# GpSimd multiplies x, down and hidden pieces by the inverse scales, in an eight-core attention and FP4 feed-forward kernel

### What does this kernel compute?

```python
def fp4_quant_dequant(x):
    shape = x.shape
    xb = x.reshape(shape[:-1] + (shape[-1] // BLOCK, BLOCK))
    scale = jnp.max(jnp.abs(xb), axis=-1, keepdims=True) / 6.0
    scale = jnp.maximum(scale, jnp.float32(1e-12))
    xn = xb / scale
    idx = jnp.searchsorted(_MID, jnp.abs(xn))
    q = _GRID[idx] * jnp.sign(xn) * scale
    return q.reshape(shape)
...
    gate = fp4_linear(x, w_gate)
    y = fp4_linear(x, w_up)
    h = jax.nn.silu(gate) * y
    return fp4_linear(h, w_down)
...
    scores = jnp.einsum('bhqd,bhkd->bhqk', q, k) * scale
    scores = jnp.where(causal, scores, jnp.finfo(scores.dtype).min)
    attn = jax.nn.softmax(scores, axis=-1)
    out = jnp.einsum('bhqk,bhkd->bhqd', attn, v)
```

### What was edited?

The four parts of the change: for the x, down and hidden pieces, VectorE's product with the inverse scales goes to GpSimd (a small product of the scales with a constant and then the large one), and ScalarE waits for GpSimd; the gate pieces stay as they were. The constant mask rows of the first two slots are loaded once near the start, for all columns, and slot 3 finds them in slot 0; the loads of the last two groups of heads are issued by ScalarE. The sums go directly from the attention tile to the compact tile. The constants of the planner are other ones, with entries of their own for casts, rests, late loads and GpSimd's products. The core of the diff:

```diff
-FIRST = {("scale", "gate"): 0.171, ("scale", "x"): 0.375, ("scale", "down"): 2.929, ("scale", "h"): 4.203,
...
-WEIGHT = 250
-
-PACE = (0, 0.294, 0.765, 0.896)
-
-LEAD = 0.67
-
-DOWN_AFTER = 0
+SHRINK_KINDS = ("h", "down", "x")
...
+FIRST = {("scale", "gate"): 0.532, ("scale", "x"): 0.411, ("scale", "down"): 1.101, ("scale", "h"): 6.967,
...
+         "weigh": 2.133, "proj": (2.165, 1.657), "mul": 7.351, "cast": 0.591, ("rest", "k"): 8.447,
+         ("rest", "q"): 8.849, "shrink": 6.336}
+WEIGHT = 200
+
+PACE = (0, 0.596, 0.639, 0.944)
+
+LEAD = 0.653
+
+DOWN_AFTER = 1
...
-LOADS = 2 * (len(STACK) + 1)
+LOADS = 2 * len(STACK)
 SLOTS = 3
+EARLY_EXTRAS = 2
+
+
+def loads_of(hg):
+
+    return LOADS + 2 * (EARLY_EXTRAS <= hg < SLOTS)
...
+SHRUNK_ON_POOL = [q for q in QUANT if q[0] in SHRINK_KINDS]
...
+        def extra_rows(hg, keys, cols):
+
+            slot = ks[hg] if keys else qs[hg]
+            dst = slot[PRODUCTS:ALL_ROWS if keys else MASK_ROWS, :, cols]
+            src = (kxscr if keys else qxscr)[:, cols]
+            return dst, src.unsqueeze(1).broadcast_to([src.shape[0], HG, src.shape[1]])
...
+            sp.wait_ge(extra_stored, 2 * 16)
+            for hg in range(EARLY_EXTRAS):
+                for keys in range(2):
+                    sp.dma_start(*extra_rows(hg, keys, slice(0, SEQ if keys else OWN))).then_inc(extras_loaded, 16)
+
...
-                sp.dma_start(sscr[b], att_of(b)[HEAD::VW]).then_inc(sums_stored[b], 16)
-                sp.wait_ge(sums_stored[b], 16)
-                sp.dma_start(compact[:, b, :], sscr[b].rearrange("h (q i) -> (h q) i", i=HG * GROUP // P)
-                             ).then_inc(sums_loaded[b], 16)
+                sp.dma_start(compact[:, b, :], att_of(b)[HEAD::VW]).then_inc(sums_loaded[b], 16)
...
-                elif name[0] == "load":
-                    load_slot(*name[1:])
+                elif name[0] == "load" and name[1] < 2:
+                    load_slot(sp, *name[1:])
...
-                act.wait_ge(scaled_ready, n + 1)
+                if q in SHRUNK_ON_POOL:
+                    act.wait_ge(shrunk_ready, SHRUNK_ON_POOL.index(q) + 1)
+                else:
+                    act.wait_ge(scaled_ready, len([p for p in QUANT[:n] if p not in SHRUNK_ON_POOL]) + 1)
...
+                elif kind == "load" and name[1] >= 2:
+                    load_slot(act, *name[1:])
...
+            def shrink(q):
+
+                rows, _ = quant_rows(q)
+                n, done = QUANT_NO[q], SHRUNK_ON_POOL.index(q)
+                b = rows.shape[1] // FP4_BLOCK
+                blocks = rows.rearrange("p (n b) -> p n b", b=FP4_BLOCK)
+                pool.wait_ge(inv_ready, done + 1)
+                nc.gpsimd.tensor_scalar(inv[:, n % 2, 0:b], inv[:, n % 2, 0:b], -FP4_DOWN, 1.0, ALU.mult, ALU.mult
+                                        ).then_inc(inv_scaled, 1)
+                pool.wait_ge(inv_scaled, done + 1)
+                nc.gpsimd.tensor_tensor(blocks, blocks, inv[:, n % 2, 0:b].unsqueeze(2).broadcast_to([P, b, FP4_BLOCK]),
+                                        ALU.mult).then_inc(shrunk_ready, 1)
...
-                link(nc.vector.reciprocal(inv[:, 0:b], nscale[:, n % 2, 0:b]))
-                nc.vector.scalar_tensor_tensor(out=blocks, in0=blocks, scalar=-FP4_DOWN,
-                                               in1=inv[:, 0:b].unsqueeze(2).broadcast_to([P, b, FP4_BLOCK]),
-                                               op0=ALU.mult, op1=ALU.mult).then_inc(scaled_ready, 1)
+                flipped = nc.vector.reciprocal(inv[:, n % 2, 0:b], nscale[:, n % 2, 0:b])
+                if q in SHRUNK_ON_POOL:
+                    flipped.then_inc(inv_ready, 1)
+                else:
+                    link(flipped)
+                    nc.vector.scalar_tensor_tensor(out=blocks, in0=blocks, scalar=-FP4_DOWN,
+                                                   in1=inv[:, n % 2, 0:b].unsqueeze(2).broadcast_to([P, b, FP4_BLOCK]),
+                                                   op0=ALU.mult, op1=ALU.mult).then_inc(scaled_ready, 1)
```

More of the change, by code:

```diff
@@ L125 @@
 POOL_KINDS = ("h", "down", "x", "gate")
-FIRST = {("scale", "gate"): 0.171, ("scale", "x"): 0.375, ("scale", "down"): 2.929, ("scale", "h"): 4.203,
[L129 to L132, removed]
-WEIGHT = 250
-PACE = (0, 0.294, 0.765, 0.896)
-LEAD = 0.67
-DOWN_AFTER = 0
+SHRINK_KINDS = ("h", "down", "x")
+FIRST = {("scale", "gate"): 0.532, ("scale", "x"): 0.411, ("scale", "down"): 1.101, ("scale", "h"): 6.967,
+         "mag": 6.355, "round": 5.257, "norm": 1.849, "weights": 0.113, "take": 1.899, "xq": 0.075, "gu": 0.776,
+         "silu": 2.173, "hid": 2.937, "h": 1.036, "down": 2.202, "add": 2.512, "tile": 1.357, "reduce": 0.755,
+         "score": 1.229, "load": 2.406, "x": 0.776, "kq": 1.492, "v": 2.513, "turn": 2.393, "exp": 2.814,
+         "weigh": 2.133, "proj": (2.165, 1.657), "mul": 7.351, "cast": 0.591, ("rest", "k"): 8.447,
[4 more added lines that the diff above has]
+DOWN_AFTER = 1
 GU_COLS = tuple((c, min(DIM, INNER - c)) for c in range(0, INNER, DIM))
@@ L250, in make_plan @@
                     deps.append(("store", name, g - 2, PARTS - 1))
-                add(f"cast{p}", ("cast", name, g, p), "act", 2 * w * act_col + 100, *deps, first=0.6)
-                add(f"rest{p}", ("rest", name, g, p), "pool", 2 * w * pool_col + 100, ("cast", name, g, p), first=0.6)
+                add(f"cast{p}", ("cast", name, g, p), "act", 2 * w * 1.0 + 100, *deps, first=FIRST["cast"])
+                add(f"rest{p}", ("rest", name, g, p), "pool", 2 * w * 2.1 + 100, ("cast", name, g, p),
+                    first=FIRST["rest", name])
         for p in range(PARTS):
@@ L257, in make_plan @@
         if g % 2:
-            for n in range(LOADS):
+            for n in range(loads_of(0)):
                 add("load", ("load", 0, g // 2, n), "sp", 700.0, ("store", "k", g, PARTS - 1),
@@ L273, in make_plan @@
             deps.append(("hid", q[1], *GU_COLS[-1]))
-        ns = dve_ns(w, 2) + 7 * w / FP4_BLOCK + 300
+        on_pool = q in SHRUNK_ON_POOL
+        ns = dve_ns(w, 1 if on_pool else 2) + 7 * w / FP4_BLOCK + 300
         add("scale", ("scale", q), "dve", ns, *deps, first=FIRST["scale", q[0]])
-        add("mag", ("mag", q), "act", act_ns(w), ("scale", q), first=FIRST["mag"])
+        if on_pool:
+            add("shrink", ("shrink", q), "pool", w * pool_col + 300, ("scale", q), first=FIRST["shrink"])
+        add("mag", ("mag", q), "act", act_ns(w), ("shrink" if on_pool else "scale", q), first=FIRST["mag"])
         deps = [("h1", q[1] - 2)] if q[0] == "h" and q[1] >= 2 else []
@@ L279, in make_plan @@
             add("round", ("round", q), "dve", dve_ns(w, 2) + 150, ("mag", q), first=FIRST["round"])
-            add("mul", ("mul", q), "pool", w * pool_col + 100, ("round", q), *deps, first=0.5)
+            add("mul", ("mul", q), "pool", w * pool_col + 100, ("round", q), *deps, first=FIRST["mul"])
         else:
@@ L334, in make_plan @@
                 deps = [[name for _, name in scores_at if BLOCKS[name[1]][0] == hg - SLOTS][-1]]
-            for n in range(LOADS if hg else 0):
-                add("load", ("load", hg, ALL, n), "sp", 700.0, *deps, lag=3500.0, first=1.5)
+            for n in range(loads_of(hg) if hg else 0):
+                add("load" if hg == 1 else "late_load", ("load", hg, ALL, n), "sp" if hg == 1 else "act", 450.0, *deps,
+                    lag=15000.0, first=FIRST["load"])
         for t in tiles_of(qb):
@@ L342, in make_plan @@
             add("tile", ("tile", b, *t), "pe", heads * keys * pe_col + 10 + 60 * heads * diagonal,
-                ("load", hg, ALL if hg else qb, LOADS - 1), late, ("consts",), *behind, first=FIRST["tile"])
+                ("load", hg, ALL if hg else qb, loads_of(hg) - 1), late, ("consts",), *behind, first=FIRST["tile"])
             add("reduce", ("reduce", b, *t), "dve", heads * keys * dve_col + 65, ("tile", b, *t), first=FIRST["reduce"],
@@ L373, in make_plan @@
         if b < LAST:
-            add("sums", ("sums", b), "sp", 2 * 700.0, ("take_acc", b), lag=4500.0)
+            add("sums", ("sums", b), "sp", 700.0, ("take_acc", b), lag=2500.0)
             add("recip", ("recip", b), "dve", 180.0, ("sums", b), first=2.0)
@@ L466, in program @@
     qxscr = nc.dram_tensor("q_extra", [PAIRS, OWN], BF16).ap()
-    sscr = nc.dram_tensor("sums", [len(BLOCKS), HG, GROUP], F32).ap()
     rscr = nc.dram_tensor("recips", [len(BLOCKS), HG, GROUP], F32).ap()
@@ L571, in program @@
         mean, std, var, rstd, nmr = (sb(name, [P, PAIRS * SHARE]) for name in ("mean", "std", "var", "rstd", "nmr"))
-        amax, inv = (sb(name, [P, PIECE // FP4_BLOCK]) for name in ("amax", "inv"))
-        nscale = sb("nscale", [P, 2, PIECE // FP4_BLOCK])
+        amax = sb("amax", [P, PIECE // FP4_BLOCK])
+        inv, nscale = (sb(name, [P, 2, PIECE // FP4_BLOCK]) for name in ("inv", "nscale"))
         top = sb("top", [P, QT, HG, OWN * SHARE // GROUP])
@@ L586, in program @@
```

(52 more changed lines are left out.)

### Where does the old version spend its time?

The page is one execution under the profiler, slowest core; times in us unless marked ns, Lnnn a source line. Parts: engine busy times, 40 slices in busy tenths (PEclk is TensorE's granted clock), DMA queues, the critical chain, the costliest instruction groups (busy, mean ns, idle before and its releaser), DMA issues. The chain is left out here.

```text
span 427.6 us, 6536 instructions; the slowest of 8 cores (421.0 to 427.6 us)
## 1 busy us (share of the span) xinstructions
PE 376.7 (88%) x2348; PEld 205.8 (48%) x2348; DVE 317.1 (74%) x585; ACT 227.4 (53%) x337; POOL 77.2 (18%) x84
## 2 busy tenths in 40 slices
PE   0698872988997998999969999999999999999997
PEld 0364661762342332456633334333445856676675
DVE  3689999559899999999578899988987640181154
ACT  2348542520550367677547675756475586766520
POOL 4037875000000021210320100211001030011010
PEclk9999995795698699999969999999999999999999
DMA  7966492892000000399610000000000000000011
GB/s 196 304 198 185 154 202 63 159 171 39 2 2 2 1 3 25 61 160 146 110 44 3 25 2 3 2 3 25 2 4 27 5 26 2 0 2 1 28 37 63
DMA packets 20430, 26.58 MB, mean 62 GB/s; under 512 B 4023, under 2 KB 16263, under 8 KB 19823
## 3 DMA queue, kind: packets, MB, share of 16 engines
q1 hardware_dynamic: 20191, 26.03, 26.8%
q0 software_dynamic: 64, 0.06, 0.2%
q10 hardware_dynamic: 144, 0.07, 0.1%
HBM read 20.23 MB, written 5.94 MB: 61 GB/s over the span
## 5 line engine op out<-in xcount | busy, mean ns | idle before, releaser
L1140 ACT ACTIVATE early<-banks 128x1024 f32<-128x1024 f32 (+3 forms) x192 | 146.1, 813 | 109.1 <-PE banks L962 107.9
L1375 DVE TENSOR_REDUCE top<-banks 128x1 f32<-128x512 f32 (+1 forms) x288 | 177.7, 682 | 20.0 <-PE banks L929 14.2
L929 PE MATMUL banks<-slot 104*128 104x512 bf16 (+1 forms) x240 | 83.3, 398 | 12.9 <-DVE top L1375 7.0
L962 PE MATMUL banks<-slot 107*128 107x512 bf16 (+3 forms) x288 | 74.7, 337 | 1.7 <-ACT early L1140 1.2
L978 PE MATMUL banks<-early,vs 128*32 128x512 f32 (+3 forms) x768 | 72.7, 497 | 0.6 <-ACT early L1140 0.6
L929 PEld LDWEIGHTS banks<-slot 104*128 104x128 bf16 x240 | 22.0, 101 | 58.2 <-issue 47.9
L962 PEld LDWEIGHTS banks<-slot 107*128 107x128 bf16 x288 | 26.4, 100 | 32.1 <-ACT early L1140 16.9
L895 PE MATMUL banks<-wguT,xqT 128*128 128x256 f32 (+1 forms) x192 | 39.3, 362 | 0.1
L895 PEld LDWEIGHTS banks<-wguT,xqT 128*128 128x128 f32 x192 | 34.6, 190 | 4.0 <-ACT xqT L1096 0.3
L978 PEld LDWEIGHTS banks<-early,vs 128*32 128x32 f32 x768 | 19.9, 110 | 32.7 <-issue 27.4
L965 PE MATMUL banks<-identb,futureb 128*128 128x128 bf16 x128 | 28.2, 223 | 0.0
(11 more groups left out here) (124 smaller groups left out, 447.9 us busy)
## 6 DMA issues: line engine op xcount, KB each, us to landing
slot<-k_parts SPq DMA_DIRECT2D x3, 768.0 KB
early<-recips SPq DMA_DIRECT2D x7, 256.0 KB
k_parts<-early SPq DMA_DIRECT2D x6, 256.0 KB, 3.3
k_parts<-hT SPq DMA_DIRECT2D x6, 256.0 KB, 4.4
slot<-k_parts SPq DMA_DIRECT2D x3, 512.0 KB
slot<-in_w_gu SPq DMA_DIRECT2D x1, 1408.0 KB, 12.8
slot<-k_parts SPq DMA_DIRECT2D x5, 256.0 KB
x_own<-in_x_own SPq DMA_DIRECT2D x4, 256.0 KB, 7.8
```

Source lines behind the costliest of these rows:

```text
L929: mm = nc.tensor.matmul(bank[:, h * keys:(h + 1) * keys], qs[s][0:MASK_ROWS, h0 + h, j * P:(j + 1) * P], ks[s][0:MASK_ROWS, h0 + h, first: ...
L962: mm = nc.tensor.matmul(bank[:, side, 0:width], ks[s][0:ALL_ROWS, h, k0:k0 + P], qs[s][0:ALL_ROWS, h, q0:q0 + width], start=True, stop=True)
L1140: nc.scalar.activation(prob[:, n % PROB_SLOTS, :, 0:width], score_slot(n)[:, :, 0:width], ACT.Exp, scale=HEAD ** -0.5).then_inc(probs_read ...
L1375: nc.vector.tensor_reduce(top[:, j % QT, h0:h0 + heads, c:c + 1], job_bank(job)[:, 0:heads * keys].rearrange("p (h c) -> p h c", h=heads), ...
```

### What were the times without the change?

| what | before |
| --- | --- |
| time, median of 3 runs | 429.56 us (428.59 to 430.27) |
| the profiled execution: time, span of its slowest core | 429.41 us, 427.6 us |
| spans of the 8 cores | 421.0 to 427.6 us |
| TensorE (PE) busy | 376.7 us, 88% |
| VectorE (DVE) busy | 317.1 us, 74% |
| ScalarE (ACT) busy | 227.4 us, 53% |
| GpSimd (POOL) busy | 77.2 us, 18% |
| mean granted TensorE clock, slowest core | 0.944 of full speed |

### What was expected?

TensorE was taken to bound the kernel at the end and VectorE before that. From 429.6 us, 4 us for VectorE's relief and 2 us for the hole came off, giving 423.6 us; predicted 423.5 us, range 415 to 431.

### What happened to the run time?

The edit cost 2.6% of the run time.

The changed kernel takes 440.43 us (median of 4 runs, 439.64 to 441.97), the kernel before 429.59 us beside it. The ratio is 1.0259 (95% interval 1.0222 to 1.0295): slower by 10.8 us. All times and ratios here are those of fast runs: in some executions, whatever the kernel, the cores of one die show a lower granted clock and the time is some per cent longer, and these are left out.

What follows compares the result with a forecast made beforehand.

Steps and rivals of the forecast that it cites:

- 4 us for VectorE's relief: Inverse-scale products leave VectorE (11.5 us); about half falls where VectorE sets the pace, 107 to 240 us: 4 us won.
- 2 us for a hole in TensorE's work near 64 us: From 64 to 75 us: mask rows loaded earlier for the first score tile and a reordered store chain give 2 us.
- the sums' direct path is off the end: The sums' direct transfer to the compact tile was held to lie off the kernel's end; no gain or loss given.
- The step on the late loads: Late loads add 14 issues to ScalarE, some 6 us, on an engine busy little over half of the span.
- The way named to the other side: Fourteen GpSimd pieces stall VectorE's two-input operations beyond the 11.5 us saved; hole's tail and reordered plan add: 433 us; slower 0.17.

### Why was the prediction wrong?

The forecast was 423.5 us, faster, by a sum of 4 us for VectorE's relief and 2 us for a hole in TensorE's work near 64 us (429.6 - 4 - 2 is 423.6). The change measured 440.4 against 429.6 us.

**The main cause was a step that the prediction dismissed in half a sentence:** "the sums' direct path is off the end". The sums of the exponentials of each block of heads and queries go to a compact tile by a small transfer, and VectorE inverts them there. The planner, which fixes the order of work on each engine, was given 3.2 us for this path instead of 5.9 us, along with other priorities, and so placed the reciprocal of block 1's sums after 5 pieces of VectorE's work behind the issue of the sums' 8 KB instead of after 19. The 8 KB need 19.7 us to land, as the bulk loads for the last two groups of heads are in flight. VectorE works in order and stands 16.1 us at that reciprocal, and TensorE 14.0 us behind it, where VectorE stood 5.6 us before. Shown both ways: with only this reciprocal (and what hangs on it) moved later in the changed kernel, VectorE's wait is 4.2 us and the time 431.5 us, ratio 1.0065 to the kernel before instead of 1.0259; with only the reciprocal moved as early in the kernel before, the wait is 18.2 us and the time 440.8 us, ratio 1.0264. I read the profile as shares of load and asked which engine is full. The question that decided was which wait stands in VectorE's queue ahead of its reductions; the 5.6 us wait for `compact<-sums` was in the waits of the kernel before and named exactly this place.

**The step on the late loads looked at the wrong cost.** It counted the issues, some 6 us of ScalarE's time, and found them harmless. That held: with the loads back on SyncE the time was 440.4 us, the same. But the loads matter as traffic, from whichever queue, and they did so before the change too: the sums' transfer took 21.35 us with the loads on its own queue and 19.74 us with them on ScalarE's, and on either it landed within 0.25 us of the load issued last. The Trainium skill, "DMA: Bandwidth & Descriptors", section "Issuing engines are not separate DMA queues", says that transfers started by different engines end up on the same 16 DMA engines and interleave there; the two traces, 21.35 and 19.74 us, agree with that.

**The 4 us for VectorE's relief were mis-sized: it was 0.6 us in the order of the kernel before.** With GpSimd's products as the only change the kernel took 429.3 against 430.0 us (ratio 0.9985, interval 0.9972 to 0.9997). From 160 to 240 us VectorE had 4.2 us less work, and TensorE's busy time there went from 72.28 to 72.50 us. A VectorE that is busy 85% of a stretch (68.13 of 80 us) was taken for what sets its pace, though TensorE was busy 90% of it. Of VectorE's 9.4 us of relief over the span, 5.5 us became waits for ScalarE's magnitudes (3.5 to 9.0 us), since each piece now comes back to it from GpSimd and ScalarE. In the changed order, which spaces the steps otherwise, the same products are worth about 4 us: with them back on VectorE the changed kernel took 444.4 us, ratio 1.0357 instead of 1.0259, and VectorE was busy 8.6 us more. The relief itself was put at 11.5 us, and the whole change brought VectorE 4.8 us (317.1 to 312.3 us), as the new order cost it 3.8 us again. So the size depends on the order, and I had worked it out from the order before, where it was wrong.

**The 2 us for the hole near 64 us did not come.** The wait of the first score tile (a product of the pass that finds each row's maximum) for its mask rows (3.7 us) is gone, but in the new order this tile stands behind TensorE's transposes of the gate weights, which wait 15.2 us for the quantised weights and begin at 74.99 us, 74.49 us before. TensorE works 0.01 us instead of 2.50 from 64 to 75 us. The end of the hole is set by the quantisation of the gates, whose last product on GpSimd ends at 74.9 us instead of 72.1; 0.9 us of that is an added product that GpSimd has in hand when the last gate piece is rounded. In the kernel before, the transposes waited for VectorE's reductions of the first tiles instead. Loading the mask rows early was not run alone.

**The way named to the other side had the wrong main mechanism.** It had VectorE's two-input operations stand while GpSimd multiplies, with a time of 433 us. Beside the added products the second rounding step of a hidden piece went from 892 to 1011 ns, 0.95 us for eight, and the products never made a kernel slower. Two-input operations did get slower in the changed kernel: the product with the inverse scales of a 768-column gate piece went from 1228 to 1818 ns. But it takes 1816 ns with the added products back on VectorE too, so it comes with the new order. That the reordered plan adds to the time was in that way as well, as a share without a size; it was nearly all of what came.

What stays open: with the reciprocal moved later the changed kernel is still 0.65% slower (0.37 to 0.93%), in spite of products worth about 4 us. By medians over the eight cores TensorE has done 2.5 us less than before by 160 us (120.1 against 122.6 us), as in the changed kernel, and 1.7 us less from 160 to 240 us (72.2 against 73.9 us), where VectorE still waits 4.2 us for the sums and TensorE 3.5 us for row transfers that are late beside the same bulk loads. Neither was taken away by a run.

### What carries over to other kernels?

A small transfer that an in-order engine waits for must be timed by what else is in flight, not by its size: here the same 8 KB took 1.7 us when no bulk loads were in flight and 19.7 us beside them. Before an order of work is changed, list the waits for transfers of the engine that frees the others' buffers, and see how much of its work stands between the issue and the wait. Time taken from an engine counts only where its work, and not a round trip through others, sets the pace.

### What did the runs show of the hardware?

- An 8 KB transfer issued 5 us after the last of 14 loads landed 19.7 us after its issue, though it was issued on another queue; on the loads' own queue it took 21.35 us. On all eight cores of both kernels the wait for it ended within 0.25 us of the landing of the load issued last, so the separate queue brought it past none of them. In the kernel before, the same 8 KB took 19.67 us beside the loads and 1.69 to 1.76 us for the six other blocks. What each DMA engine did with the two queues the traces don't show. The Trainium skill, "DMA: Bandwidth & Descriptors", section "Queues, rings and completion order", says that the write to a transfer's semaphore lands only after every earlier write of the same DMA engine, across its queues; that would fit the two landings together, and no run here tells it from bandwidth shared by packets.
- TensorE's granted clock was 1.00 from 160 to 200 us in the changed kernel (core 6), 0.64 from 200 to 216 us, where TensorE was busy 1.55 us of 16, and 0.88 from 216 to 240 us. In the kernel before (core 7) the same stretches have 1.00, 0.99 and 0.86, so the hole did not lower the clock behind it by what can be seen here. Values between 0.5 (1.2 GHz) and 1.00 (2.4 GHz) are means of a stretch with both levels in it.
